# Building the moving operand of a one-hot sort with sixteen short vector operations a batch

**Profile.** One profiled execution on the slowest core, in us unless ns is written; L12 is line 12 of the kernel. 1 busy time (PEld: TensorE's weight loads), 2 busy tenths in 40 slices (PEclk: granted clock), 3 DMA queues, 4 the chain that ended last, 5 costly groups with the idle time before them and its releaser, 6 DMA issues. The chain is left out here.

```text
span 10390.2 us, 195559 instructions
## 1 busy us (share of the span) xinstructions
PE 6537.5 (63%) x56556; PEld 5578.3 (54%) x56557; DVE 5851.3 (56%) x9170; ACT 2357.2 (23%) x5007; POOL 6548.8 (63%) x6528
## 2 busy tenths in 40 slices
PE   3433444442588888888466666666677777777565
PEld 2333444442466666666455555555656666666465
DVE  4466555544566666665411111115878888888786
ACT  0122333320133333333000000004740000000153
POOL 4777777774377777776377777773027777777400
PEclk6555555555677777777555555555558888888755
DMA  2111111111122222221123332335743333333374
GB/s 53 47 46 46 44 45 43 45 46 31 45 52 51 52 52 51 52 52 40 43 77 78 77 77 77 78 77 161 241 140 103 104 105 103 104 103 104 104 243 151
DMA packets 567617, 842.91 MB, mean 81 GB/s; under 512 B 166602, under 2 KB 229100, under 8 KB 567560
## 3 DMA queue, kind: packets, MB, share of 16 engines
q1 hardware_dynamic: 332632, 514.90, 15.4%
q0 software_dynamic: 234928, 327.28, 14.6%
HBM read 652.22 MB, written 189.42 MB: 81 GB/s over the span
## 5 line engine op out<-in xcount | busy, mean ns | idle before, releaser
L291 POOL DMA_INDIRECT gate_a_G<-gate_table,idx_now x1616 | 1530.9, 947 | 1119.3 <-DVE idx_now L312 600.2
L291 POOL DMA_INDIRECT mean_G<-x_pad,idx_now x1616 | 1806.0, 1118 | 556.5 <-issue 507.3
L291 POOL DMA_INDIRECT attention_G<-att_table,idx_now x1616 | 1613.1, 998 | 592.4 <-issue 503.4
L291 POOL DMA_INDIRECT edge_a_G<-edge_table,idx_now x1616 | 1535.1, 950 | 705.6 <-issue 466.2
L344 PE MATMUL PS<-mean_G,mean_OH 128*128 128x65 f32 x3232 | 741.6, 421 | 1225.5 <-DMA mean_G<-x_pad,idx_now 1205.5
L2162 PEld LDWEIGHTS PS<-parts,gate_a_OHT 128*128 128x128 bf16 x19392 | 1352.7, 112 | 108.7 <-issue 108.7
L312 DVE COPY idx_now<-src_idx 128x8 uint32 (+1 forms) x408 | 73.6, 181 | 2358.1 <-DMA edge_a_G<-edge_table,idx_now 1282.0
L344 PEld LDWEIGHTS PS<-mean_G,mean_OH 128*128 128x128 f32 x3232 | 704.5, 330 | 1273.3 <-issue 1273.3
L2162 PE MATMUL PS<-parts,gate_a_OHT 128*128 x19392 | 1387.3, 245 | 0.0
L1483 PE MATMUL PS<-attention_MSG,attention_OH 128*128 128x260 f32 x3232 | 1193.9, 547 | 297.6 <-DVE parts L1407 297.6
L1483 PEld LDWEIGHTS PS<-attention_MSG,attention_OH 128*128 128x128 f32 x3232 | 884.8, 282 | 541.4 <-DVE parts L1407 329.0
(11 more groups left out here) (459 smaller groups left out, 9653.1 us busy)
## 6 DMA issues: line engine op xcount, KB each, us to landing
held<-gate_a_HS SPq DMA_DIRECT2D x202, 260.0 KB, 2.3
gate_b_HS<-held SPq DMA_DIRECT2D x202, 260.0 KB, 3.3
attention_KEYS<-key_flat SPq DMA_DIRECT2D x203, 256.0 KB
one_hots<-mean_OHB SPq DMA_DIRECT2D x202, 256.0 KB, 2.0
edge_a_KEYS<-key_flat SPq DMA_DIRECT2D x202, 256.0 KB, 3.9
held<-edge_a_HS SPq DMA_DIRECT2D x202, 256.0 KB, 2.1
edge_b_HS<-held SPq DMA_DIRECT2D x202, 256.0 KB, 3.3
edge_b_OH<-one_hots SPq DMA_DIRECT2D x202, 256.0 KB, 3.2
```

Source lines behind the costliest of these rows:

```text
L291: pool.indirect_dma_start(out=ring(s, u), out_offset=None, in_=table, in_offset=bass.IndirectOffsetOnAxis(ap=idx_now[:, s, u:u + 1], axis= ...
```

**Timings so far.**

| | before |
|---|---|
| time, median of 3 runs (lowest to highest) | 10401.16 us (10397.91 to 10406.0) |
| time of the profiled execution | 10392.05 us |
| span of the profiled execution | 10390.2 us |
| VectorE busy | 5851.3 us (56%) |
| GpSimd busy | 6548.8 us (63%) |
| TensorE matmul busy | 6537.5 us (63%) |
| ScalarE busy | 2357.2 us (23%) |
| stretch 1040 to 2260 us: VectorE busy | 632.92 us of 1220 |
| stretch 1040 to 2260 us: GpSimd busy | 961.36 us of 1220 |
| stretch 1040 to 2260 us: TensorE matmul busy | 576.46 us of 1220 |
| stretch 1040 to 2260 us: ScalarE busy | 464.63 us of 1220 |

**Computes.**

```python
gathered = xs[src]
sums = jax.ops.segment_sum(gathered, dst, num_segments=N_NODES)
counts = jax.ops.segment_sum(jnp.ones((src.shape[0],)), dst, num_segments=N_NODES)
return sums / jnp.maximum(counts, 1.0)[:, None]
```

**Change tried.** The high one-hot `OHH` and the product are replaced. For each of eight tiles and two fields, one `tensor_scalar` over 64 columns compares the iota with the tile's high part (a scalar of each partition) and multiplies by the payload (a second such scalar). The high part is kept in f32 instead of f16, since it is now read as a scalar. `OHH`, the semaphore `high` and the waits between the two operations go.

```diff
-        hi16 = unit(3).bitcast(F16)[:, 0:KP]
+        hi32 = unit(3)
...
-            OHH = ph.sb("OHH", [P, B, LB], F16)
...
-            low, high, moving = ph.sem("low"), ph.sem("high"), ph.sem("moving")
+            low, moving = ph.sem("low"), ph.sem("moving")
...
                         if s == 0:
                             hot(OHL, s, b, iotaF[:, :], lo32).then_inc(low, 1)
-                        if not (isinstance(b, int) and b == 0):
-                            dve.wait_ge(moving, b)
-                        nc.vector.tensor_tensor(
-                            OHH[:, :, :], iotaF[:, 0:LB].unsqueeze(1).to_broadcast([P, B, LB]),
-                            hi16[:, bass.ds(b * B, B)].unsqueeze(2).to_broadcast([P, B, LB]),
-                            ALU.is_equal).then_inc(high, 1)
-                        dve.wait_ge(high, b + 1)
-                        nc.vector.tensor_tensor(
-                            MV[:, s], OHH[:, :, :].unsqueeze(2).to_broadcast([P, B, 2, LB]),
-                            pay[:, bass.ds(b * B, B), :].unsqueeze(3).to_broadcast([P, B, 2, LB]),
-                            ALU.mult).then_inc(moving, 1)
+                        for u in range(B):
+                            one = bass.ds(b * B + u, 1)
+                            for f in range(2):
+                                ins = nc.vector.tensor_scalar(
+                                    MV[:, s, u, f, :], iotaF[:, 0:LB], hi32[:, one],
+                                    pay[:, one, f:f + 1].rearrange("p o f -> p (o f)"), ALU.is_equal, ALU.mult)
+                        ins.then_inc(moving, 1)
...
-                    link(nc.vector.tensor_copy(hi16, tmp2))
+                    link(nc.vector.tensor_copy(hi32, tmp2))
```

**Forecast.** GpSimd's gathers were taken to bound the sort's stretch; cutting their waiting from 2.0 to about 1.15 us in each of 104 half-turns gains 90 us, giving 10310 us, range 10225 to 10405 us.

**Effect.** Run time went down by 0.78%.

| | before | after |
|---|---|---|
| time, median of 4 runs each (lowest to highest) | 10399.53 us (10397.1 to 10406.0) | 10317.2 us (10311.83 to 10321.28) |
| ratio to before, 95% interval | | 0.9922 (0.991 to 0.9935) |
| span of the profiled execution | 10390.2 us | 10314.3 us |
| stretch of the sort | 1248.4 us | 1160.9 us |

A forecast was written before the change was run, and what follows sets the result against it.

The forecast's parts named there:

- GpSimd sets the pace and VectorE has room: Stretch of the sort: gathers wait only for their own issue, 12.1 us a half-turn; VectorE stands idle 4.96 us of it.
- The short operations were put at 0.17 to 0.23 us each: 32 operations over 64 columns a half-turn: 5.4 to 7.4 us in place of 3.84 us busy, fitting into VectorE's idle time.
- The way to a slower kernel: Short operations cost about 0.33 us each, VectorE needs over 13 us a half-turn: about 10500 us; slower by over 0.2%: chance 0.17.
- a gather waits until the VectorE operation has ended: Gathers in the sort: one access waits for one VectorE operation's end; 0.94 us undisturbed, 1.19 on average, 210 us lost.
- The VectorE operation under way: In the sort, whatever VectorE operation is running holds a gather's one access, and no more than that one operation.
- The sum by squared lengths: Expected wait of the sort's gathers goes by VectorE operations' squared lengths: 7.0 falls to about 4.1 a half-turn, gaining 90 us.
- The loss left: Gathers' waiting in a half-turn after the change: about 1.15 us, down from 2.0 us.

**Why the prediction was right, and where it was right by luck.**

The main cause: in the stretch where the sort rides on the gathers, GpSimd sets the pace, and its gathers were held by the product of the moving operand, which reads two tensors from SBUF: a gather met by it ends only 0.82 us after the product has ended, in place of 0.94 us after its own start. Before, the product held gathers for 163.6 us in all; after, the short operations in its place hold them for 0.5 us. The two one-hots that stayed took 77 us of that back, since they now fall worse against the gathers. The holds went from 205.4 to 118.3 us, and the stretch from 1248.4 to 1160.9 us. A half-turn below is eight gathers with two sort batches; there are 104 of them.

- That GpSimd sets the pace and VectorE has room was right. The short operations were put at 0.17 to 0.23 us each and took 0.229 us, the upper end; VectorE's wait for rows fell from about 5 to 1.4 us a half-turn and is still there. The way to a slower kernel, 0.33 us each, didn't come: a record shows 0.30 us, but each starts before the one ahead of it has ended.
- That a gather waits until the VectorE operation has ended was right: the gathers held by the one-hot in the kernel after ended 0.81 to 0.82 us after it, each of the 103.
- "The VectorE operation under way", whatever its form, was wrong. With the product made by a reduction of the same 1.22 us that reads one tensor, none of the 104 gathers that met it with 0.64 us of it left on average was held, and the stretch took 1111.5 us in place of 1248.4. The 32 short operations were given about 1 of 4.1 parts of the remaining loss, and had 0.5 of 118.3 us.
- The sum by squared lengths, in which an operation's hold goes by the square of its length because the operations are taken to fall evenly against the gathers, was the step that failed. The release of a held gather sets the next one 1.25 us behind it, and the operations follow in a fixed order, so nearly the same meeting repeats every half-turn. The product and the high one-hot had 57% of the squares and 80% of the loss. Four idle short operations in front of each product, with nothing taken away, gave 0.9884 of the time of before, though the squares go up; eight gave 0.9953, since half of the products were then met near their start again. With only the high one-hot cut up into eight short operations and the product kept, the time was 0.9906 of before, as large a gain as the whole change (0.9922), though that one-hot had held gathers for 1.6 us only.
- The loss left, the time by which gathers are still held, was forecast at 1.15 us a half-turn and is 118.3 / 104 = 1.14. The one-hots alone have it, 117.4 us where the squares gave them about 0.84 us a half-turn or 87 us, and the short operations' share was not there. Two errors of the same size cancelled, so 10310 us against 10317.2 is better than the reasons for it.

That the product's hold comes from its two tensors in SBUF is shown by the reduction, the effect of the place by the two runs with idle work. The one-hot of the gather batch says the same in the kernel before: with both inputs in SBUF it held all 21 gathers that it met, with the iota in PSUM none of 20. That the one-hots' larger hold after the change comes from their place is read from the traces, where they are the same operations and only how much of the 1.21 us one-hot is left when a gather meets it is different (it held 16 gathers before and 103 after); no run moved them alone. A run with sixteen slightly faster operations a batch (0.209 us each) is in line with it: the same one-hot held 45.9 us there in place of 87.1.

**What to carry to other kernels.**

Where indirect gathers set the pace, sum what each took beyond its undisturbed time, and by which VectorE operation: that is the most that recasting VectorE's work can bring. Look at the operands of those operations first, and only then at their length: the reduction of the same 1.22 us with one tensor cost the gathers nothing here, and neither did a one-hot of 1.23 us with one of its two tensors in PSUM. The two one-hots that are left hold 117 us in the kernel after; reading their iota from PSUM is the next thing to try, and no run here did. Don't take meetings of two periodic engines as random: read from the timeline where in the long operation the gather falls, since four idle operations that moved the products by some two thirds of a microsecond gave 1.2%, the removal of the products 0.8%, and such a gain can go with the next change of any duration.

**What the runs showed of the hardware.**

- A VectorE operation with two tensors from SBUF (the one-hots and the product here) holds an indirect gather that starts inside it until it ends; the 0.82 us that follow are not touched. Which of the two is first is settled within some 0.05 us. In all seven traces, 1710 gathers started 0.05 us or more behind the start of such an operation and over 0.13 us before its end, and all were held; 495 started less than 0.035 us behind it or up to 0.13 us ahead of it, and it held none of them. Between 0.035 and 0.05 us it went both ways: in the kernel before 84 were held there, for about 1.05 us, and 16 passed.
- A gather that passes costs the operation little: at 1616.88 in the run with eight idle operations the gather took 0.95 us and the product 1.25 us in place of 1.23. The Trainium skill, page "SBUF — State Buffer", section "SBUF: two separate sides", has whichever of the two starts first hold the pair of ports for the whole instruction and the other block fully. For VectorE's two-tensor operations the traces agree; the gather of 0.94 us cost the product 0.02 to 0.08 us at most, so it doesn't hold the pair for its whole record.
- A short operation with the payload as a second tensor (one element, repeated) started 0.196 us after the one before it, one with the payload as a second scalar 0.223 us, and one with a single scalar 0.163 us (medians), all over 64 columns.
- One tensor from SBUF is not free in every form. Before the sort starts, in the kernel before, a cast of 1664 columns held a gather until its end:

```profile
1007.36 1.03 DVE L911 CAST parts<-parts 128x1664 f32<-128x1664 int32 x1
1007.75 1.45 POOL L291 DMA_INDIRECT mean_G<-x_pad,idx_now  x1 [0.30 <-issue]
```

There too, gathers that started up to 0.16 us ahead of the copy of eight indices were stretched, 45 of 46, by up to 0.29 us, where a `tensor_scalar` over 1664 16-bit columns came behind the copy; with a one-hot behind it the same copy stretched none of 72. Which of the pair does it is not shown. The Trainium skill, page "SBUF — State Buffer", section "Who interferes with whom", counts copies, casts and `tensor_scalar` among the operations that can enter a two-port mode and then contend. The reduction here stretched none of its gathers. The short operations of the kernel after stretched 8 by over 0.03 us and the eight idle ones 51, by 0.07 us at most.
